# Linear attention in a fused four-part network: the keys' sum moves ahead of a normalisation on VectorE, and a weight split moves to GpSimd

**Profiler page.** One profiled execution on the slowest core, in us unless ns is written; L12 is line 12 of the kernel. 1 busy time (PEld: TensorE's weight loads), 2 busy tenths in 40 slices (PEclk: granted clock), 3 DMA queues, 4 the chain that ended last, 5 costly groups with the idle time before them and its releaser, 6 DMA issues. The chain is left out here.

```text
span 3848.0 us, 95186 instructions
## 1 busy us (share of the span) xinstructions
PE 3526.3 (92%) x25840; PEld 2444.1 (64%) x25841; DVE 3224.2 (84%) x10948; ACT 2886.8 (75%) x6075; POOL 1983.8 (52%) x2284
## 2 busy tenths in 40 slices
PE   7999859679999999999999995999998989999997
PEld 5777648545555555555555554777776567777755
DVE  6888556669898989898989985999997789999876
ACT  2333435589999999999999975999996479999834
POOL 1323337635454545454545555777773167777612
PEclk9999979889999999999999997999999999999998
DMA  1000111200000000000000000000000000000001
GB/s 32 11 10 11 45 67 51 78 12 2 7 2 7 2 7 3 6 3 6 3 6 3 3 1 25 1 0 0 0 0 12 0 7 0 0 0 0 0 0 44
DMA packets 58048, 45.11 MB, mean 12 GB/s; under 512 B 7389, under 2 KB 51490, under 8 KB 57762
## 3 DMA queue, kind: packets, MB, share of 16 engines
q1 hardware_dynamic: 53282, 34.06, 3.0%
q0 software_dynamic: 4608, 9.45, 0.9%
HBM read 30.38 MB, written 13.11 MB: 11 GB/s over the span
## 5 line engine op out<-in xcount | busy, mean ns | idle before, releaser
L270 PE MATMUL bank<-a_hid,a_w_f 128*128 128x512 f32 x1024 | 523.9, 594 | 0.0
L924 ACT ACTIVATE l_pb<-l_sm,l_nmx,l_rs 128x128 f32<-128x128 f32 x1024 | 494.3, 493 | 0.1
L380 ACT ACTIVATE a_hid<-bank,a_cols 128x512 f32<-128x512 f32 x512 | 347.3, 687 | 76.1 <-PE bank L46 74.9
L416 DVE TENSOR_SCALAR a_xn<-bank,a_mv,a_rstd 128x128 f32<-128x128 f32 x1024 | 347.8, 403 | 15.2 <-POOL a_rstd L500 5.9
L44 PE MATMUL bank<-a_x_lo,a_w_f_hi 128*128 128x512 f32 x512 | 343.4, 671 | 18.3 <-DVE a_x_lo L424 15.6
L500 POOL TENSOR_TENSOR a_rstd<-a_ve,a_mhalf 128x4 f32<-128x4 f32 x256 | 321.4, 1256 | 21.4
L498 POOL TENSOR_SCALAR a_ve<-a_mv 128x4 f32<-128x4 f32 x256 | 72.0, 281 | 447.0 <-DVE a_mv L75 447.0
L515 POOL TENSOR_TENSOR a_y<-a_att,xw_all 128x512 f32<-128x512 f32 x128 | 165.7, 1295 | 179.2 <-ACT a_att L398 179.2
L1021 DVE CUSTOM_DVE_ANT_0 l_sm<-bank,l_band 128x128 f32<-128x128 f32 x1024 | 234.0, 286 | 26.3 <-PE bank L797 21.9
L511 POOL TENSOR_TENSOR a_y<-a_ffo,xw_all 128x512 f32<-128x512 f32 x128 | 186.5, 1457 | 132.7 <-ACT a_ffo L386 132.6
L70 DVE BATCH_NORM_STATS2 a_st<-bank 128x6 f32<-128x128 f32 x1024 | 227.1, 284 | 22.4 <-PE bank L255 15.3
(11 more groups left out here) (303 smaller groups left out, 11288.2 us busy)
## 6 DMA issues: line engine op xcount, KB each, us to landing
l_xt<-in_L_attn_hidden_states SPq DMA_DIRECT2D x64, 64.0 KB, 1.8
x_tok<-xw_all SPq DMA_DIRECT2D x16, 256.0 KB, 2.3
gn_y<-y_tok SPq DMA_DIRECT2D x16, 256.0 KB, 2.9
a_w_f<-in_L_attn_Wf SPq DMA_DIRECT2D x16, 256.0 KB, 2.8
out_x<-n_xn SPq DMA_DIRECT2D x16, 256.0 KB, 2.3
ex_w<-in_L_ffn_W SPq DMA_DIRECT2D x8, 256.0 KB, 4.6
l_w_qkv<-in_L_ffn_wqkv SPq DMA_DIRECT2D x2, 768.0 KB, 4.2
ex_xin<-x_tok,src_all POOLq DMA_INDIRECT x72, 2.6
```

Of the source, the lines that this page charges most:

```text
L270: return pe.matmul(bank[:, F, :], w_f2[:, f, :], hid[:, f, :], start=(f == 0), stop=(f == FT - 1))
L380: act.activation(hid[:, f, :], bank[:, H + f % 2, :], ACT.Gelu_apprx_tanh, bias=col_f1(b, f)).then_inc(h_done, 1)
L416: last = dve.tensor_scalar(dst[:, c, :], tiles(src)[:, c, :], mv[:, i, c, 0:1], rstd[:, i, c:c + 1], ALU.subtract, ALU.mult)
L924: a = act.activation(pb[:, c % 2, h, :], sm[:, h, :], ACT.Exp, bias=nmx[:, h:h + 1], scale=rs[:, cc, h:h + 1], accum_out=psum[:, c % 2, h: ...
```

**Starting point.**

| what | value |
|---|---|
| median of three runs | 3849.35 us (3847.69 to 3850.32) |
| profiled execution | 3850.11 us, span in the trace 3848.0 us |
| busy TensorE / VectorE / ScalarE / GpSimd, whole span | 92% / 84% / 75% / 52% |
| same, 1383.0 to 1565.3 us (about 16 steps of one block) | 179.52 / 166.10 / 169.75 / 89.46 of 182.30 us |
| VectorE's weight copy and difference, eight each | median 420 ns and 692 ns |
| VectorE's keys' sum, 128 | 678 / 1178 / 1691 ns, least / median / most |

**Task.**

```python
def _block(x, p):
    residual = x
    q, k, v = x @ Wq + bq, x @ Wk + bk, x @ Wv + bv
    Q = elu(q) + 1.0
    K = elu(k) + 1.0
    KV = einsum('nsh,nsh->nh', K, v)
    Ksum = sum(K, axis=1)
    Z = 1.0 / (Q * Ksum[:, None, :] + EPS_Z)
    V = Q * KV[:, None, :] * Z
    attn = gelu(V @ Wo + bo)
    x = _layernorm(attn + residual, ln1_s, ln1_b)
    residual = x
    h = gelu(x @ Wf1 + bf1)        # 128 -> 512
    ff = gelu(h @ Wf2 + bf2)       # 512 -> 128
    x = _layernorm(ff + residual, ln2_s, ln2_b)
    return x
```

**Modification.** VectorE's sum for the keys (`kk` and `ksum` of sequence n-1) is put ahead of the first norm's four normalisations (of n-4) in its list. The weights' rounded copy and difference go from VectorE's list, at the end of step 4, to the end of GpSimd's step 4, behind the addition of the attention's residual, with a wait for the last first product of the block before; VectorE's copy stood behind the same wait.

```diff
             if there[3]:
                 ...
                 dve.tensor_scalar(qv[:, seq(n, 3), :], zz[:, :], nva[:, old], va[:, old], ALU.mult, ALU.add).then_inc(v_done, 1)
-            if there[4]:
-                dve.wait_ge(rs1_done, done(at - 4))
-                dve.wait_ge(u1_mm, done(at - 5))
-                norm(T1, xn1, 0, xn1_done)
             if there[1]:
                 one = bass.ds(seq(n, 1), 1)
                 dve.wait_ge(ek_done, done(at - 1))
                 dve.wait_ge(kv_done, done(at - 2))
                 dve.scalar_tensor_tensor(out=kk[:, :], in0=ex[:, 1, :], scalar=1.0, in1=re[:, 1, :],
                                          op0=ALU.min, op1=ALU.add, accum_out=ksum[:, one]).then_inc(k_done, 1)
+            if there[4]:
+                dve.wait_ge(rs1_done, done(at - 4))
+                dve.wait_ge(u1_mm, done(at - 5))
+                norm(T1, xn1, 0, xn1_done)
...
-            if isinstance(n, int) and n == 4 and there[0]:
-
-                dve.wait_ge(w_f1_in, (blk + 1) * 16)
-                dve.tensor_copy(w_f1_hi[:, :], w_f1[:, :]).then_inc(w_hi_done, 1)
-                dve.wait_ge(w_hi_done, blk + 1)
-                dve.tensor_tensor(w_f1_lo[:, :], w_f1[:, :], w_f1_hi[:, :].bitcast(F32), ALU.subtract).then_inc(w_f1_split, 1)
...
                 pool.tensor_tensor(y1[:, :], att[:, :], xw[:, seq(n, 3), :], ALU.add).then_inc(y1_done, 1)
+            if isinstance(n, int) and n == 4 and has(blk, n, 0):
+                pool.wait_ge(w_f1_in, (blk + 1) * 16)
+                apart(pool, g)
+                pool.wait_ge(h_mm, part_done(at - 5, FT - 1))
+                apart(pool, g)
+                pool.tensor_copy(w_f1_hi[:, :], w_f1[:, :]).then_inc(w_hi_done, 1)
+                pool.wait_ge(w_hi_done, blk + 1)
+                apart(pool, g)
+                pool.tensor_tensor(w_f1_lo[:, :], w_f1[:, :], w_f1_hi[:, :].bitcast(F32), ALU.subtract).then_inc(w_f1_split, 1)
```

**After the run.** Change in run time: -0.33%.

The kernel after takes 3838.43 us (median of 12 runs, 3834.63 to 3840.56) and the kernel before 3850.1 us beside it: a ratio of 0.9967, 95% interval 0.9958 to 0.9976, so 12 us faster. The forecast was 3844 us in a range of 3836 to 3852. The profiled execution took 3838.01 us.

A forecast was written before the change was run, and what follows sets the result against it. TensorE was taken to set the attention stage's pace, busy 179.52 of 182.30 us a block. The turn's 2 us and the weights' split's 3 us, together about 5 of 3849.35, gave 3844 us, between 3836 and 3852.

The forecast's parts named there:

- the sum is long because it meets the addition: VectorE's keys' sum in the attention stage: 0.68 us alone, 1.18 in the median, long when it meets GpSimd's addition.
- some 0.5 us a step of VectorE's time comes back: Keys' sum ahead of the four normalisations: it runs before GpSimd's addition starts, returning about 0.5 us a step to VectorE.
- the normalisations, ending later by the sum's 0.7 us, hold up nothing: First norm: normalisations end near 1513.95 instead of 1513.26, TensorE loads their first tile at 1514.85, so nothing is lost.
- most of VectorE's gain turns into waiting for TensorE: Attention stage: most of the gain becomes waiting for TensorE's transposes, as TensorE has only 2.8 us to give in 182.
- the weights' split fits into GpSimd's idle time and saves about 3 us: Split fits GpSimd's 3.49 us idle; VectorE loses 0.69 and 0.42 us, TensorE feels about 0.4, eight times: 3 us.
- a step takes about 11.4 us: Attention stage: a step takes about 11.4 us, and VectorE's time counts only where TensorE waits for it.
- the block's turn: Where TensorE waited 2.49 us for VectorE's low part: VectorE arrives perhaps 0.3 us earlier, 7 times, 2 us.
- The likeliest outcome: Whole kernel: time within 0.2% of before, chance 0.62; faster by over 0.2% had 0.30, slower by over 0.2% 0.08.
- The strongest way to the other side: Moved sum meets GpSimd's inverse deviation, stays at 1.6 us or more; 0.15 us in 128 steps makes 3868; slower: 0.08.

**Why the prediction was right within its range and wrong about the place.**

The main cause: before, VectorE's sum for the keys met GpSimd's addition of the feed-forward's residual and took 1141 ns in the mean; moved ahead of the first norm's normalisations it runs before that addition and takes 683. VectorE then has the low part of the normalised input (what its rounding leaves over, which TensorE multiplies next) ready in time, and the loop steps of 11.70 us, about every second one, become 11.41. With this move alone the kernel took 3844.45 us against 3850.23; with the old order kept and the addition cut to 8 of 512 columns it took 3845.02 us, the sum 681 ns in the median, and the loop steps were the same 11.41. The shorter addition is no gain by itself: in the new order it left the time at 3844.78 us. The change as a whole took 3838.43 us against 3850.1.

- That the sum is long because it meets the addition, and that some 0.5 us a step of VectorE's time comes back: right in the mean, 0.46 us, but not in each step. Before, 75 of the 128 sums took over 1.0 us and 52 under 0.70, and the long ones lay mostly in the loop. In a step before, where the sum began second, it ended at 1434.20 us, 0.54 behind the addition's end (1432.38 + 1.28 = 1433.66), and all 75 long sums ended 0.54 to 0.56 us behind it, however far behind its start they began; where the two began within 0.03 us of each other or the addition began second, it was the addition that grew, from 1.28 to 1.84 us at most. The Trainium skill, "SBUF — State Buffer", section "Who interferes with whom", says that a VectorE instruction with two SBUF inputs and a GpSimd instruction that reads SBUF hold a shared port in turn, and that whichever comes second waits for the other's end. The trace agrees with it, and even the tiny product behind the sum (128 x 1 elements) waits in the new order, 431 ns in the median where it took 160.
- That the normalisations, ending later by the sum's 0.7 us, hold up nothing: right. In a step of the loop they ended at 1426.78 us, and TensorE's transposes of their output began at 1428.06; it is VectorE that waits there, not TensorE.
- That most of VectorE's gain turns into waiting for TensorE: right. Its wait ahead of the norm's scaling rose from 4.4 to 54.0 us.
- That the weights' split fits into GpSimd's idle time and saves about 3 us: right in the steps. The split's step fell from 11.84 to 11.41 us, seven times, 3.1 us in all; with the split moved alone the first block was 1.8 us shorter too. In time, the split moved alone gave 3849.65 us, which can't be told from before.
- That a step takes about 11.4 us, so that the only place left for the sum's gain is the block's turn (where its written-out steps give way to the loop), worth 2 us: this step failed. The steps were not all alike. Most of the written-out ones took 11.41 us, and this was taken for all, but in the loop TensorE lost 0.3 us in about every second step because the low part came late. Seven loop steps in each of six blocks lost 6.1 us this way, and the loop of the first block another 1.2. At the turn, where the 2 us were expected, TensorE still waited 2.2 to 2.5 us for VectorE in each of six blocks, as before, and six turns together took 157.6 us against 158.3, while they lie between 157.6 and 160.9 over the six kernels run.
- So the measured 3838.43 us lies within the range of 3836 to 3852, but the forecast of 3844 us had half of the measured gain. Of its 5 us, 2 came from a place that gave nothing that can be told from its own scatter, and the loop's share was not in the sum; that the range held is in part luck. The likeliest outcome, within 0.2% of before, was given 0.62 and didn't come: the kernel is 0.33% faster, for which the chance was 0.30.
- The strongest way to the other side, that the sum would now meet GpSimd's inverse deviation and stay long, didn't come: the longest of 128 sums takes 693 ns.

What stays open is the turn. The two moves alone gave 5.8 and 0.6 us in the medians and together 11.7. The 5 us of difference lie within what the intervals leave: 0.9981 times 0.9997 is 0.9978, where each of the two has an interval of 0.0009 to either side, and the change as a whole lies between 0.9958 and 0.9976. In the traces, one for each kernel, the steps away from the turn save 8.6 and 3.9 us in the two parts and 12.2 in the whole, which adds up within 0.4; the turn, with 1.1 and 2.0 us lost in the parts and 0.7 gained in the whole, doesn't. What sets its length in a block stays open.

**What to carry to other kernels.**

When a VectorE instruction with two operands on chip memory has a median far above its least time (1178 against 678 ns here), look in the timeline for a GpSimd instruction that began just ahead of it; placing the one before the other can take the meeting away without any change to the work. What that is worth is read from the length of every step of the engine that sets the pace, not from one or two of them: here 0.3 us lost in half of the loop's steps, too small for the list of long waits, brought the larger part of what the steps gained, while the waits of 2.5 us that the list shows stayed.

**What the runs showed of the hardware that was not expected.**

- Rounded copies wait as well. GpSimd's rounded copy of 128 x 512 took 0.62 us at least, in the kernel with the split moved alone, and 1.08 to 1.09 in the median in both kernels that have it. In seven of eight blocks of the kernel after, it began 0.06 to 0.08 us behind VectorE's addition for the queries (line 470, two operands on chip memory) and took 1.08 to 1.09 us, and VectorE's own rounded copy of the input, which began some 0.53 us behind it, took 0.83 us instead of 0.41.
- TensorE, VectorE and ScalarE stand still at the turn of blocks 1 to 6: before and after, VectorE's low part follows 3.1 to 3.4 us of "issue" there. In blocks 0 and 7 it follows 0.2 to 0.3 us. By the code, the loop of blocks 1 to 6 is reached by a jump back of the outer loop, and that of blocks 0 and 7 by running on. The Trainium skill, "Runtime: NRT & Kernel Launch", section "Instruction fetch mechanics", says that a taken branch out of the fetched window stalls the engine until the target is fetched; the stall with the jump agrees with it, but no run here shows that the fetch is its reason. In the kernel after, the step at the entry took 13.8 to 14.1 us in three blocks and 15.6 to 15.9 in three others, with the same code and in the same execution.
- One step of the loop costs VectorE about 0.4 us of "issue" ahead of the low part in blocks 0 to 6, and about 0.21 in the last block, whose loop stands by itself behind the outer one.
